# A graph kernel in a sorted pass and four hops: part of one batch's rows fetched by SyncE, the dense pass and a repair moved

### What does this kernel compute?

```
# x: (50000, 128) f32; src, dst: (25000,) int32, src sorted by dst; e: (25000, 4); attr: (25000, 70)
# layer 0
ni, nj = x[src], x[dst]
f  = elu(concat([ni, nj, ni - nj, attr[:, :65]]) @ Wf + bf) * (attr[:, 0:1] < 8)
a  = tanh((ni @ Wq) * (f @ Wk) * 128**-0.5 @ Wa)
s  = exp(a) / exp(segment_sum(a, src))[src]
x1 = layernorm(x + (x + segment_sum(s * f, src)) @ Wu + bu)
# layer 1: both directions of every edge, weights divided by their sum at the receiving node
f(y) = segment_sum(y[src3] * e3, dst3)      # 4 heads of 32; self loops weigh 0
k1 = f(x1); k2 = f(x1 + k1/3); k3 = f(x1 + (k2 - k1/3)); k4 = f(x1 + (k1 - k2 + k3))
out = layernorm(x1 + x1 + (k1 + 3*(k2 + k3) + k4) / 8)
```

### What does the change do?

A tile `gs_s` is added for batch 47, the last but one. SyncE fetches some of its columns row by row: it loads four row numbers from SBUF into registers and issues four DMAs of one row each. In the own pass and in hops 0, 1 and 2 it fetches 4 of the 8 columns (512 rows a stage), in hop 3 all 8 (1024 rows), in equal shares behind the stores of batches 0 to 42; GpSimd gathers only what is left of batch 47. The dense pass takes 44, 44 and 46 slots in hops 0, 1 and 2, from batch 1 on, in place of one for every batch. The repair behind the own pass moves in between the last steps of the pass, with tiles of its own, and in hops 1 and 2 the running total of the last batch is added in one piece behind the carry.

```diff
+DSLOTS = 44
...
+        SPB = NB - 2
+        gs_s = sb("gs_s", [128, B, W], F32, stage)
+        own_rows_in = sem("s_rows_in")
+        rows_in = [sem(f"h_rows_in{i}") for i in range(4)]
+        SP_COLS = [4, 4, 4, 8]
...
+        def share_of(units, b):
+            span = SPB - 4
+            return range(b * units // span, (b + 1) * units // span) if b < span else range(0)
...
+        def fetch(sp, regs, index, c0, n, to, table, done):
+            p, c = n // 2 if len(to) == 8 else n, (n % 2 if len(to) == 8 else 0) * 4
+            sp.load(regs, index[p:p + 1, c0 + c:c0 + c + 4])
+            for i in range(4):
+                row = sp.snap(regs[i], min_val=0, max_val=table.shape[0] - 1)
+                sp.dma_start(to[c + i][p:p + 1, :], table[bass.DynSlice(row, 1), :]).then_inc(done, 16)
...
 own_sync:
+                for n in share_of(128, b):
+                    fetch(sp, regs, edge_id, SPB * B, n, [gs_s[:, j, :] for j in range(4)], rows_e, own_rows_in)
 own_gpsimd:
-                for j in range(B):
+                for j in range(4 if b == SPB else 0, B):
...
 own_scalar (the ops of the repair, moved from behind the loop):
+                if b == NB:
+                    act.wait_ge(f_carried, 1)
+                    act.activation(decay1[:, :], z_psum[1][:, D:D + 1], ACT.Exp, scale=-1.0).then_inc(f_dec, 1)
+                if b == NB + 1:
+                    act.wait_ge(f_turned, 1)
+                    act.copy(xa_t1[:, :], turned_psum[:, 0:128]).then_inc(f_turned_sb, 1)
...
 own_vector (x_a0, x_a at b == NB; res1, its statistics at b == NB + 1):
-            v.wait_ge(s_normed, NB)
+            v.wait_ge(s_turned_sb, NB * 2)
             for h in range(H):
                 v.tensor_tensor_scan(e_sum[:, h, :], cont[:, :], edge_s[:, :, h], 0.0, ALU.mult, ALU.add
                                      ).then_inc(wt_set, 1)
...
 hop:
+            def dense_at(b):
+                if h < 3 and 1 <= b <= (DC + 4 - 2 * DSLOTS if h == 2 else DSLOTS):
+                    return h * DSLOTS + b - 1
+                return None
...
+            def fetch_share(sp, regs, b):
+                cols = [gx_s[:, j * D:(j + 1) * D] for j in range(SP_COLS[h])]
+                for n in share_of(128 * SP_COLS[h] // 4, b):
+                    fetch(sp, regs, far_row, SPB * B, n, cols, source, rows_in[h])
...
-                    if h < 3 and b < NB:
-                        d_load(sp, done + b + 1)
+                    if dense_at(b) is not None:
+                        d_load(sp, dense_at(b) + 1)
...
+                    fetch_share(sp, regs, b)
...
-                    for j in range(B):
+                    for j in range(SP_COLS[h] if b == SPB else 0, B):
...
-                    if h < 3:
-                        d_vector(v, done + b)
+                    if dense_at(b) is not None:
+                        d_vector(v, dense_at(b))
```

More of the change, by code:

```diff
@@ L184, in build @@
         tmp1 = sb("tmp1", [128, 1], F32, held)
-        iota_done, idx_a, idx_b, idx_c, idx_zero, ends_in, w_in, u_in, e_sb_in, pad_out = (sem(n) for n in (
-            "iota_done", "idx_a", "idx_b", "idx_c", "idx_zero", "ends_in", "w_in", "u_in", "e_sb_in", "pad_out"))
+        iota_done, idx_a, idx_b, idx_c, idx_zero, ends_in, w_in, e_sb_in = (sem(n) for n in (
+            "iota_done", "idx_a", "idx_b", "idx_c", "idx_zero", "ends_in", "w_in", "e_sb_in"))
         pt0_zero, zero_set, neg_w_set = sem("pt0_zero"), sem("zero_set"), sem("a_neg_w_set")
@@ L266, in _ @@
                     if s == 10:
-                        sp.dma_start(wu[:, :], Wu[:, :]).then_inc(u_in, 16)
+                        sp.dma_start(wu[:, :], Wu[:, :]).then_inc(w_in, 16)
                         for i in range(B):
                             sp.dma_start(bu8[:, i, :], bu.rearrange("(o n) -> o n", o=1).to_broadcast([128, D])
-                                         ).then_inc(u_in, 16)
+                                         ).then_inc(w_in, 16)
                     if s == DECODE - 2:
@@ L279, in _ @@
                         sp.dma_start(far_d.rearrange("(p c) -> p c", c=SN), far_pair[:, :]).then_inc(far_out, 16)
[L280 removed]
+                        sp.wait_ge(far_out, 32)
                         sp.dma_start(far_late[:, :, :], far_d[LATE * 2 * ST:NS * 2 * ST]
@@ L293, in _ @@
                     sp.wait_ge(put_out[i], put_count(i))
-                sp.wait_ge(far_out, 16 + LATE // FAR_STEPS * 16)
-                sp.wait_ge(pad_out, 16)
-                sp.wait_ge(u_in, 16 * (1 + B))
+                sp.wait_ge(far_out, 32 + LATE // FAR_STEPS * 16)
+                sp.wait_ge(w_in, 96 + 16 * (1 + B))
             @block.gpsimd
@@ L722, in build @@
         stats = sb("stats", [128, B, 6])
+        stats1 = sb("fix_stats", [128, 6])
+        mv1 = sb("fix_mv", [128, 2])
+        log_v1, rstd1, shift1 = (sb(n, [128, 1]) for n in ("fix_log_v", "fix_rstd", "fix_shift"))
         mv = [sb(f"mv{i}", [128, B, 2]) for i in range(3)]
@@ L734, in build, with gt, wait_gs @@
         gs = [sb(f"gs{i}", [128, B, W], F32, stage) for i in range(NG)]
+        SPB = NB - 2
[3 more added lines that the diff above has]
+        SP_COLS = [4, 4, 4, 8]
+        def gt(b):
+            return gs_s if b == SPB else gs[b % NG]
+        def share_of(units, b):
+            span = SPB - 4
+            return range(b * units // span, (b + 1) * units // span) if b < span else range(0)
+        def wait_gs(e, b):
+            e.wait_ge(x_in[b % NG], rows_landed(b))
+            if b == SPB:
+                e.wait_ge(own_rows_in, 128 * 4 * 16)
+        def fetch(sp, regs, index, c0, n, to, table, done):
[4 more added lines that the diff above has]
+                sp.dma_start(to[c + i][p:p + 1, :], table[bass.DynSlice(row, 1), :]).then_inc(done, 16)
         da = [sb(f"da{i}", [128, B, D + 1], F32, stage) for i in range(3)]
@@ L749, in rows_landed @@
         def rows_landed(b):
-            return (len(range(b % NG, NS, NPT)) * Q * 2 + times(b, NG) * B) * 16
+            return (len(range(b % NG, NS, NPT)) * Q * 2 + times(b, NG) * B - (4 if b == SPB else 0)) * 16
         def da_stored(b):
@@ L773, in z_view, with own_sync @@
             return z_psum[b % 2].rearrange("p (f j) -> p f j", j=B)
-        def own_sync(sp):
+        def own_sync(sp, regs):
             for b in range(NB + 2):
@@ L820, in own_tensor @@
                 pe.wait_ge(s_da, b + 1)
-                pe.wait_ge(x_in[b % NG], rows_landed(b))
+                wait_gs(pe, b)
                 for j in range(B):
@@ L824, in own_tensor @@
                     pe.matmul(o, da[b % 3][:, j, 0:D], ident[:, :], start=True, stop=False)
-                    t = pe.matmul(o, gs[b % NG][:, j, FX:FX + D], ident[:, :], start=False, stop=True)
+                    t = pe.matmul(o, gt(b)[:, j, FX:FX + D], ident[:, :], start=False, stop=True)
                     if j % 4 == 3:
                         t.then_inc(s_turned, 1)
+            pe.wait_ge(s_last, NB + 1)
+            pe.matmul(z_psum[1][:, 0:D + 1], chain[:, :], last_z[:, :], start=True, stop=True).then_inc(f_carried, 1)
             update(NB - 1)
[L829 to L834, removed]
             pe.wait_ge(f_sum, 2)
@@ L839, in own_tensor @@
             pe.matmul(turned_psum[:, 512:512 + D], xa_t1[:, :], wu[:, :], start=False, stop=True).then_inc(f_mm, 1)
+            pe.wait_ge(wt_set, 9)
+            pe.matmul(z_psum[1][:, 512:512 + H], chain[:, :], e_last[:, :], start=True, stop=True
+                      ).then_inc(last_done, 1)
         def own_scalar(act):
@@ L852, in copy_rows @@
             def copy_rows(b):
-                act.wait_ge(x_in[b % NG], rows_landed(b))
+                wait_gs(act, b)
                 if b >= 2:
                     act.wait_ge(s_da, b - 1)
-                act.copy(z_view(b), gs[b % NG][:, :, FZ:FZ + D].rearrange("p j f -> p f j")).then_inc(s_copied, 1)
+                act.copy(z_view(b), gt(b)[:, :, FZ:FZ + D].rearrange("p j f -> p f j")).then_inc(s_copied, 1)
             def root(b):
@@ L866, in own_scalar @@
             for b in range(NB + 2):
-                if 2 <= b:
+                if 2 <= b <= NB:
                     root(b - 2)
@@ L886, in own_scalar @@
                 if b < NB:
-                    act.copy(edge_s[:, b * B:(b + 1) * B, :], gs[b % NG][:, :, FE:FE + H])
+                    act.copy(edge_s[:, b * B:(b + 1) * B, :], gt(b)[:, :, FE:FE + H])
+                if b == NB + 1:
+                    root(b - 2)
+                    act.wait_ge(f_norm, 3)
+                    act.activation(log_v1[:, :], mv1[:, 1:2], ACT.Ln, bias=eps_t[:, 0:1]).then_inc(f_log, 1)
+                    act.wait_ge(f_log, 1)
+                    act.activation(rstd1[:, :], log_v1[:, :], ACT.Exp, scale=-0.5).then_inc(f_log, 1)
                 if 2 <= b:
@@ L932, in own_vector @@
                     z, zf = z_psum[b % 2], z_view(b)
-                    v.wait_ge(x_in[b % NG], rows_landed(b))
+                    wait_gs(v, b)
```

(118 more changed lines are left out.)

44 lines of the change are left out of this document (10 added, 34 removed).

### Where does the old version spend its time?

How to read it: one execution, slowest core, us unless ns; L and a number is a source line. 1 busy time by engine, 2 the same in 40 slices (tenths; PEclk the granted TensorE clock), 3 DMA queues, 4 the chain that set the end, 5 groups by cost and what they waited for, 6 DMA issues and landing times.

```text
span 4390.3 us, 28408 instructions
## 1 busy us (share of the span) xinstructions
PE 1291.7 (29%) x6274; PEld 1043.5 (24%) x6274; DVE 2328.9 (53%) x5709; ACT 1441.4 (33%) x3235; POOL 2647.5 (60%) x2760
## 2 busy tenths in 40 slices
PE   3556653656667122233123222233100000000000
PEld 3555553545456112222122221122000000000000
DVE  5455431455556555555467665566755434434433
ACT  2333343555556122222233332233312222222222
POOL 5555554555553656564666664666756667667675
PEclk7676776788888555555555555555555555555555
DMA  3343355454454233333566664566744333333332
GB/s 85 121 136 129 114 139 141 136 157 148 152 159 146 88 116 119 109 120 122 171 207 209 213 213 160 182 206 208 251 162 135 100 97 109 113 103 110 106 107 71
DMA packets 275540, 622.37 MB, mean 142 GB/s; under 512 B 100403, under 2 KB 143558, under 8 KB 269119
## 3 DMA queue, kind: packets, MB, share of 16 engines
q1 hardware_dynamic: 179784, 421.87, 27.6%
q0 software_dynamic: 94672, 198.33, 17.0%
q10 hardware_dynamic: 912, 0.36, 0.0%
HBM read 318.98 MB, written 310.84 MB: 143 GB/s over the span
## 4 chain that ended last, share of the span: by engine, by line
another core or an unknown queue 24%; DVE 21%; issue 19%; POOL 8%; ACT 7%; PE 2%; DMA 1%; POOLq 0%; DVEq 0%; ACTq 0%
DVE psum L1437 6%; POOL gs L1307 4%; POOL out_dram L1199 3%; DVE da L1447 3%; DVE tn L1402 2%; PE psum L813 2%; DVE stats L922 1%; DVE d_stats L1142 1%; DVE psum L947 1%; DVE psum L1418 1%; DVE new_res L918 1%; ACT normed L1169 1%; DVE d_res L1137 1%; ACT psum L1373 1%
## 5 line engine op out<-in xcount | busy, mean ns | idle before, releaser
L1307 POOL DMA_INDIRECT gs<-u,far_row x1176 | 1119.3, 952 | 513.3 <-issue 361.8
L791 POOL DMA_INDIRECT gs<-rows_e,edge_id x392 | 370.7, 946 | 330.8 <-DVE new_res L918 190.6
L320 POOL DMA_INDIRECT pt<-in_x_dram,idx x392 | 380.5, 971 | 308.0 <-DMA rows_e<-pt 191.8
L1089 PE MATMUL psum<-bu,first_row 128*128 128x384 f32 (+1 forms) x262 | 212.0, 912 | 1194.8 <-DVE d_res L1137 871.5
L1373 ACT ACTIVATE psum<-da 128x512 f32<-128x512 f32 x288 | 172.9, 600 | 1180.9 <-DVE tn L1402 411.8
L1199 POOL DMA_INDIRECT out_dram<-normed,out_idx x392 | 393.6, 1004 | 224.4 <-issue 120.9
L1307 POOL DMA_INDIRECT gs<-x1s,far_row x392 | 371.8, 948 | 219.3 <-issue 125.4
L1437 DVE TENSOR_TENSOR_SCAN psum<-goes_on,psum 128x1024 f32<-128x1024 f32 (+1 forms) x200 | 449.3, 2246 | 15.9 <-remote 9.3
L1418 DVE TENSOR_TENSOR psum<-gs,psum 128x1024 f32<-128x1024 f32 x192 | 233.1, 1214 | 273.0 <-DMA gs<-u,far_row 224.4
L1341 PE MATMUL psum<-last_z,chain 128*128 128x128 f32 x8 | 2.9, 457 | 1224.4 <-DVE last_z L1443 1224.4
L1089 PEld LDWEIGHTS psum<-bu,first_row 128*128 128x128 f32 (+1 forms) x262 | 64.0, 304 | 1244.2 <-DVE d_res L1137 905.4
(11 more groups left out here) (236 smaller groups left out, 4380.9 us busy)
## 6 DMA issues: line engine op xcount, KB each, us to landing
u<-da SPq DMA_DIRECT2D x144, 512.0 KB
rows_e<-pt SPq DMA_DIRECT2D x48, 1056.0 KB
gs<-total SPq DMA_DIRECT2D x98, 512.0 KB
total<-tn SPq DMA_DIRECT2D x96, 512.0 KB
da_d<-da SPq DMA_DIRECT2D x49, 516.0 KB
x1s<-normed SPq DMA_DIRECT2D x49, 512.0 KB
gs<-u SPq DMA_DIRECT2D x49, 512.0 KB
gs<-x1s SPq DMA_DIRECT2D x49, 512.0 KB
```

The source lines that it names most:

```text
L320: g.indirect_dma_start(pt[i][:, j, r, FX:FX + D], None, x[:, :], bass.IndirectOffsetOnAxis(ap=idx[:, r, s, j:j + 1], axis=0)).then_inc(x_i ...
L791: g.indirect_dma_start(gs[b % NG][:, j, :], None, rows_e[:, :], bass.IndirectOffsetOnAxis(ap=edge_id[:, c:c + 1], axis=0)).then_inc(x_in[b ...
L1089: pe.matmul(d_new_psum[0:P, 0:RR * D], first_row[:, 0:P], bu8[:, 0:RR, :].rearrange("p r f -> p (r f)"), start=True, stop=False)
L1307: g.indirect_dma_start(gx[b % 4][:, j * D:(j + 1) * D], None, source[:, :], bass.IndirectOffsetOnAxis(ap=far_row[:, c:c + 1], axis=0)).the ...
```

### How long did it take before?

| what | before |
|---|---|
| median of 3 runs (lowest to highest) | 4400.93 us (4390.11 to 4412.23) |
| time of the profiled execution | 4392.05 us |
| its span | 4390.3 us |
| busy: POOL / DVE / ACT / PE | 60% / 53% / 33% / 29% of the span |
| gathers and indirect stores on POOL, each | 946 to 1004 ns busy |
| own pass, with its repair, to the first gather of hop 0 | from about 740 to 1442 us |
| hop 0, first gather to the first of hop 1 | 1442 to 2064 us |
| last gathers and output | to 4390 us |

### What happened to the run time?

Change in run time: +11.5%.

| | before | after |
|---|---|---|
| median (lowest to highest), 10 runs each | 4399.42 us (4387.23 to 4412.23) | 4909.63 us (4889.5 to 4916.92) |
| ratio of the runs | | 1.1154, 95% interval 1.1134 to 1.1174 |
| span of the profiled execution | 4390.3 us | 4891.3 us |

A forecast was written before the change was run, and what follows sets the result against it. GpSimd's gathers and VectorE's chain were taken to bound the kernel in turns. Hops 0 to 3 save 7, 8, 4 and 8 us, the repair 6: 33, about 30 after SyncE's delays; forecast 4370 us, range 4335 to 4440.

The forecast's parts named there:

- That fits beside the stores: SyncE, each batch of about 12.5 us: issuing 12 row fetches takes 4.4 us, row numbers and addresses as much again.
- The strongest way to slower: SyncE: 1.2 us a row, over 14 us a batch, stores and loads held back; 260 us, ending near 4630; slower 0.24.
- The gathers: GpSimd: four fewer in own pass and hops 0 to 2, 5 us each; eight fewer in hop 3, 10 us, 8 counted.
- The dense pass: Last four batches lose dense steps, 1.7 us of VectorE each: about 7 us in hop 0, 8 in hop 1 with gathers.
- The repair: Between own pass and hop 0: taking the repair with its short waits out of there saves about 6 us.

The follow-up runs named there:

- fixed rows: Changed kernel with SyncE's 3072 one-row DMAs of rows fixed at build time, unused, one instruction each; GpSimd gathers all of batch 47: 4517.89 us, 77 us above before.

### Why was the prediction wrong?

The prediction was 4370 us, in 4335 to 4440, for 33 us saved and next to nothing paid; measured were 4909.63 us.

**The step that failed: "That fits beside the stores".** Of the 12 rows that SyncE fetches in a batch I wrote that they fit. I priced them at 8.8 us in a batch of 12.5 us, 4.4 us for issuing 12 DMAs and as much again for registers; hop 3, with 24 rows in about 23 us, I did not price apart. At the fast pace that is close: in hop 0 one batch's share, with its three loads of row numbers, took 7.2 us (from 1720.7 to 1727.9), 0.42 us a row. But SyncE does not keep this pace. In the changed kernel it falls 122 times into a stretch in which every instruction takes 0.70 us, so that a row with its three or more instructions takes over 2 us; 1708 of the 4891 us pass in them. The main cause of the 510 us is this: 9984 instructions were put into SyncE's program, 8320 of them in the hops, ahead of the loads of the running total and of the dense pass. SyncE works part of them off at 0.70 us each in stretches that last 32 to 34 us in hop 3 and up to 73.5 us at the start of a hop, and VectorE and TensorE wait for the late loads (958 and 912 us, waits that overlap in part), GpSimd then for VectorE (539 us in place of 232), and the hop is held up. Three runs show it. Without the row fetches, all else kept, the kernel took 4450.1 us beside 4441.2 of before. With the same number of instructions that are only waits met long before, with no DMA and no register work, it took 4848.5 us, so 407 us come without fetching any row. With the 3072 row DMAs as one instruction each it took 4517.9 us, 77 us above before. (The last two are one run each.)

**The strongest way to slower** was seen from the right side and mis-sized. It said that a row costs SyncE 1.2 us, that stores and loads are then held back, and that the time ends near 4630. In hop 3 the mean is about that, some 48 rows in a cycle of 58 us; but it was priced by the mean, as 1.5 us more in a batch. With half the rows in hop 3, and none in hops 0 to 2, the mean load fits with room and hop 3 still took 94 us more than without. Nor is it the length of a stretch that counts: with one instruction for a row the stretches were the longest of all, and hop 3 took 11 us more. What orders the runs is how long the instructions between two loads of the total take at the slow pace, beside the mean time of a batch of hop 3 in the kernel before, 23 us (1129 over 49). I estimate it as their number times 0.70 us: 80 instructions, 56 us, with the fetches as changed and with waits in their place, where hop 3 took 245 and 186 us more than the 1138 without fetches; 41, 29 us, with half the rows (94 us more); 26, 18 us, with one instruction for a row (11 us more). I had given all ways to slower 0.24, with rows that show SyncE's DMAs issued 0.37 us apart, but none that showed it executing a long run of instructions.

**The gathers.** Four fewer were to give 5 us in the own pass. The sum of 33 us leaves these 5 out: its terms are 7, 8, 4 and 8 us for the hops and 6 for the repair. With SyncE fetching rows in the own pass alone, that pass took 691 us against 723 with none, and the kernel 4393.9 us against 4435.5 of before: more than predicted. Only about 5 us of the 32 are the issue time of four gathers; what the rest is stays open. It does not come from the batch with fewer gathers alone: at gather 352, ahead of that batch, the pass was already 18 us ahead (586 us after its first gather against 604). What fewer gathers gave in the hops no run shows by itself; every hop with fetches took longer.

**The dense pass.** Its steps were taken out of the last batches of hops 0 and 1. I counted 7 to 8 us saved in each, and nothing against it in hop 2. Before, hops 0 and 1 took 49 steps each and hop 2 the last 33; now they take 44 and 44, and hop 2 takes 43. With this, the repair and the total moved but no row fetched by SyncE, hop 0 took 621 us (622 before), hop 1 613 (620) and hop 2 609 (577), on a chip about 1% slower. I moved work out of two tails and did not ask where it went; the kernel came out even (ratio 1.0016).

**The repair** was moved in between the last steps of the own pass. 6 us were to come from that. From the last gather of the own pass to the first of hop 0 it took 49.7 us before, 54.7 us with the repair moved and no row fetches, 48.6 us in the changed kernel. GpSimd waits there for the stores of `da_d` and then of `x1s`: in the kernel without row fetches 34.34 and 14.95 us. So the move gained nothing by itself, and the short waits between its operations were not what set its end.

**Still open.** What starts and ends a slow stretch. That instructions reach SyncE one at a time in it is the reading that fits most of this: the pace is the same for a wait, a register operation and a DMA, it comes back with plain waits, and bytes and instructions of the instruction queue match at 64 bytes. It is argued, not shown; no row follows a single block of instructions to SyncE. The packets of the instruction queue, 8192 bytes or 128 instructions each, do not come with the stretches either. In the stretch from 4001.7 to 4033.9 us of the changed kernel not one moved; these are all its queues in that time (packets, MB, share of 16 engines' span):

```profile
q0 software_dynamic: 816, 1.43, 16.0%
q1 hardware_dynamic: 39, 0.03, 0.3%
```

Fewer instructions did not make the stretches shorter in hop 3: their middle length was about 32 us in the changed kernel, 38 with waits, 60 with half the rows and 75 with fixed rows. So a plain supply of so many instructions a microsecond is not the explanation either. A rival that no run tests is the recording itself: every run here, the kernel before included, has a recorded span and clock, so none shows whether SyncE would fall into the slow pace unrecorded. The Trainium skill, Runtime: NRT & Kernel Launch, section Instruction fetch mechanics, says that a sequencer streams its program while it runs the block before, and that this is hidden because it dispatches more slowly than the blocks arrive. If the stretches are this fetch, the runs here disagree for SyncE, 1708 us of one kernel; the measurement decides.

### What carries over to other kernels?

Price a long run of added instructions on an issuing engine by the slowest pace that a trace shows, here 0.70 us each, and by what stands behind it in program order, not by the mean of its load. Look for that pace on every engine: in the kernel before TensorE showed it and SyncE did not. Before work is put on an engine that looks idle, list what it issues: with only stores behind it (the own pass here) the kernel with 512 fetched rows was faster, ratio 0.9891; with loads behind it that other engines wait for, 12 rows a batch already cost 94 us in one hop. And where work is moved between stages, count the steps that the receiving stage gets.

### What did the runs show of the hardware?

- SyncE has two paces. At the fast one a met wait took 0.06 us, a register operation 0.04, a load of four row numbers 0.56 and a one-row DMA 0.23; at the slow one each takes 0.70 us or a multiple. The change between them is sudden, and in hop 3 of the changed kernel the fast part mostly lasted 24 to 27 us (111 to 130 instructions), the slow one 32 to 34.
- The slow pace needs no DMA of its own: the kernel with waits alone spent 2297 us in it. The kernels with SyncE's short program (before, and without row fetches) show none on SyncE, nor do the hops of the kernel that fetches rows in the own pass alone.
- TensorE falls into the same pace: in the kernel before matmuls that waited for nothing started 2.10 us apart, three times 0.70, and at 74 us the next ones 0.21 us apart.
- The one-row DMAs themselves are cheap at the fast pace and did not slow the large transfers down noticeably: with 3072 of them at one instruction each hop 3 took 1149 us, against 1138 with none.
